# When a mixture of experts orders its side work: batch 7's norm and tables, blanks and puts moved by some tiles

**Trace summary.** How to read it: one execution, slowest core, us unless ns; L and a number is a source line. 1 busy time by engine, 2 the same in 40 slices (tenths; PEclk the granted TensorE clock), 3 DMA queues, 4 the chain that set the end, 5 groups by cost and what they waited for, 6 DMA issues and landing times.

```text
span 984.9 us, 24471 instructions
## 1 busy us (share of the span) xinstructions
PE 947.1 (96%) x7675; PEld 806.4 (82%) x7675; DVE 790.2 (80%) x3077; ACT 724.5 (74%) x2044; POOL 284.0 (29%) x326
## 2 busy tenths in 40 slices
PE   7789899899999999999999999999999999999996
PEld 7689899777777878787878787877778786999996
DVE  8858788778788789789879778978978987776667
ACT  3577567577777777878777878777877777788883
POOL 5657303131111011221312221220100111567553
PEclk9999999999999999999999999999999999999998
DMA  9567556222121121121112112110111113556577
GB/s 242 188 195 242 167 164 189 79 43 45 27 40 38 26 42 39 46 39 45 41 45 39 46 40 45 35 52 25 41 39 26 43 51 107 146 156 205 176 222 214
DMA packets 93695, 90.83 MB, mean 92 GB/s; under 512 B 30272, under 2 KB 69344, under 8 KB 93568
## 3 DMA queue, kind: packets, MB, share of 16 engines
q1 hardware_dynamic: 80496, 68.65, 24.8%
q0 software_dynamic: 8512, 18.50, 7.1%
q10 hardware_dynamic: 4560, 2.12, 0.8%
HBM read 64.75 MB, written 24.48 MB: 91 GB/s over the span
## 4 chain that ended last, share of the span: by engine, by line
PE 83%; DVE 5%; ACT 3%; issue 3%; DMA 3%; POOL 2%; SPq 0%; POOLq 0%; ACTq 0%; DVEq 0%
PE psum L2288 15%; PE psum L2277 14%; PE psum L2234 13%; PE psum L2126 9%; PE psum L2296 7%; PE psum L2077 7%; PE psum L2078 7%; PE psum L2079 7%; POOL x_slots L720 2%; PE psum L2089 1%; PE psum L2099 1%; PE psum L1990 1%; ACT arena L979 1%; ACT arena L858 1%; PE psum L1983 1%
## 5 line engine op out<-in xcount | busy, mean ns | idle before, releaser
L979 ACT ACTIVATE arena<-arena,neg_max 128x512 f32<-128x512 f32 (+3 forms) x512 | 281.2, 556 | 1.6 <-DVE neg_max L1742 1.6
L1742 DVE CUSTOM_DVE_ANT_0 arena<-psum,causal 128x512 f32<-128x512 f32 (+3 forms) x512 | 217.7, 486 | 3.0 <-PE psum L2234 3.0
L987 ACT ACTIVATE arena<-psum 128x512 f32<-128x512 f32 x192 | 107.8, 596 | 140.9 <-PE psum L2277 140.9
L2288 PE MATMUL psum<-arena 128*64 128x512 f32 (+3 forms) x1024 | 152.0, 439 | 0.7 <-DVE arena L1755 0.7
L922 ACT ACTIVATE arena<-psum,b_t 128x256 f32<-128x256 f32 (+1 forms) x332 | 123.3, 452 | 39.0 <-PE psum L2079 33.0
L2277 PE MATMUL psum<-ident,arena 128*128 128x128 f32 x1280 | 150.5, 273 | 1.1 <-ACT arena L979 0.7
L2126 PE MATMUL psum<-w_sb,arena 128*128 x1192 | 147.9, 277 | 0.0
L739 POOL DMA_INDIRECT arena<-y_tiles,y_at x64 | 60.9, 952 | 292.7 <-PE psum L2234 206.9
L2277 PEld LDWEIGHTS psum<-ident,arena 128*128 128x128 f32 x1280 | 141.9, 142 | 1.7 <-ACT arena L979 1.1
L2126 PEld LDWEIGHTS psum<-w_sb,arena 128*128 128x128 f32 x1192 | 141.8, 194 | 0.0
L2288 PEld LDWEIGHTS psum<-arena 128*64 128x64 f32 x1024 | 68.2, 137 | 83.8 <-issue 73.9
(11 more groups left out here) (311 smaller groups left out, 1940.1 us busy)
## 6 DMA issues: line engine op xcount, KB each, us to landing
w_raw<-in_L_ffn_W_dram SPq DMA_DIRECT2D x66, 256.0 KB
arena<-inv_dram SPq DMA_DIRECT2D x128, 128.0 KB, 3.0
xg<-x_slots SPq DMA_DIRECT2D x55, 144.0 KB
arena<-in_L_ffn_W_dram SPq DMA_DIRECT2D x17, 256.0 KB, 2.7
arena<-y_rows SPq DMA_DIRECT2D x16, 256.0 KB, 4.7
y_tiles<-y_sb SPq DMA_DIRECT2D x27, 128.0 KB, 1.8
x_slots<-blank SPq DMA_DIRECT2D x18, 144.0 KB
out_dram<-xs ACTq DMA_DIRECT2D x8, 256.0 KB, 3.4
```

What stands on the lines that cost most here:

```text
L979: ins = act.activation(prob_tile(i, h, t), prob_tile(i, h, t), ACT.Exp, scale=-1.0, bias=neg_max[i % 2][:, h, t:t + 1], accum_out=row_sum[ ...
L987: act.activation(four_turned(g), turned_bank(i, g), ACT.Copy).then_inc(pt_act, 1)
L1742: ins = dve.tensor_tensor_reduce(out=prob_tile(i, h, t), in0=score_tile(t, h), in1=causal[:, SEQ - (t + 1) * P:SEQ], scale=-1.0, scalar=-2 ...
L2288: ins = pe.matmul(RING_C[m, k * P:SEQ], v_sb[i // V_PAIRS % 2][:, k, col:col + DH], probs_t[:, h * 10 * P + PT_COL[k]:h * 10 * P + PT_COL[ ...
```

**Timings so far.**

| what | value |
|---|---|
| median of 3 runs | 982.85 us (982.78 to 984.33) |
| profiled execution | 986.62 us, its span 984.9 us |
| busy | PE 947.1 us (96%), DVE 790.2 (80%), ACT 724.5 (74%), POOL 284.0 (29%) |
| first mixture | up to about 180 us |
| second mixture | its first up matmuls at 824.6 us |
| PE busy in 840 to 860, 880 to 900, 900 to 920 | 18.44, 20.00, 18.55 of 20 us |
| PE busy in 960 to 985 | 17.47 of 25 us |
| PE's longest wait between 100 and 232 us | 2.9 us, transposes of an xg tile for DMA xg<-x_slots |
| the end's chain | scatter y_rows 4.73 us, fetch of y_rows 4.02 us, then sums |

**Task.**

```python
x = x + 0.5 * ffn(layernorm(x))     # top 2 of 8 experts, 128 -> 512 -> 128
x = x + attention(layernorm(x))     # 16 heads of 64, causal
x = x + 0.5 * ffn(layernorm(x))

def ffn(x):
    weights, top_idx, mask = _router(x, Wr, br, top_k=2)
    for e in range(8):
        h = relu(x @ W1[e] + b1[e])
        y = h @ W2[e] + b2[e]
        out = out + y * (weights[:, :, e] * mask[:, :, e])[:, :, None]
```

**Change tried.** In the second mixture: table 1 is ordered at tile 7/8 and written at tile 10 (was 1/2 and 3), batch 7's norm ends at tile 4, its logits are at tile 6 (was 5), its count at 10 (was 8), table 2 is written at tile 16 (was 14). The eight blanks, issued together before tile 21, go out four before tile 19 and four before tile 20, each after the last table is there. Batch 7's eight puts come alone after the results of tile 10, a pair after each of the up matmuls of tiles 12 to 15 (was: singly between the results of tiles 9 to 13); the results after that wait for up matmuls of later tiles, the lag shrinking by a tile every six. Batch 6's third and fourth pair of puts wait for the last step of attention, no longer for up matmuls; three steps of the last sums go ahead of the last result but one. In the first mixture, the pairs of puts from 34 on wait for up matmuls at an even pace: `up_ps` counts two a tile, and the last pair waits for 39 (was 38).

```diff
--- before.py
+++ after.py
@@ -128,6 +128,7 @@
 
     DIRECT = NTS[1] - 2
     assert done_after(BATCH - 2) <= DIRECT
+    BLANK_BEHIND = {TABLES[1][-1][0] - 2: (0, 4), TABLES[1][-1][0] - 1: (4, 4)}
 
     RING, YRING = [5, 3], 12
     BEHIND = 5
@@ -135,7 +136,7 @@
     BLANK_AT = EARLY + 4
     WHOLE_AT, LAST_AT, NORM_AT = 1, 9, NTS[0] - 6
     FETCH_AT, COMBINE_AT = 34, 34
-    LAST_PUT_AT = 9
+    LAST_PUT_AT = 10
 
     ctx = ExitStack()
     with ctx:
@@ -581,6 +582,9 @@
                 row, e = known[f, n]
                 if f == 0 and 0 <= n - BLANK_AT < EXPERTS:
                     blank_ends(0, n - BLANK_AT, 1)
+                if f == 1 and n in BLANK_BEHIND:
+                    sp.wait_ge(tabled, tables(1, len(TABLES[1]) - 1))
+                    blank_ends(1, *BLANK_BEHIND[n])
                 before = last_user(c)
                 if before is None and c >= RING[1]:
                     sp.wait_ge(wt_ps, 8)
@@ -593,8 +597,6 @@
                 if starts_table(f, n):
                     t = table_of(f, n)
                     if t == len(TABLES[f]) - 1:
-                        if f == 1:
-                            blank_ends(1, 0, EXPERTS)
                         sp.wait_ge(blanked[f], 16 * (EXPERTS + 1))
                     if f == 1:
                         for b in TABLES[f][t][2]:
@@ -773,10 +775,8 @@
                     pool.wait_ge(wt_ps, 8)
                 if number_put in range(22, 34, 2):
                     pool.wait_ge(up_ps, 1 + 3 * (number_put - 22) // 2)
-                if number_put in range(34, 40, 2):
-                    pool.wait_ge(up_ps, 17 + 3 * (number_put - 34) // 4)
-                if number_put in range(40, 64, 2):
-                    pool.wait_ge(up_ps, 2 * (EARLY + 2) + 9 * (number_put - 40) // 11)
+                if number_put in range(34, 64, 2):
+                    pool.wait_ge(up_ps, 2 * EARLY + 1 + 8 * (number_put - 34) // 10)
 
             for u in range(U1):
                 pool.wait_ge(routed, u + 1)
@@ -831,12 +831,16 @@
                 if j == 2:
                     pool.wait_ge(z_ps, STEPS - 1)
                 if j == 4:
-                    pool.wait_ge(up_ps, 2 * FIRST[1] + 4)
+                    pool.wait_ge(pt_ps, PT_USES * STEPS)
                 if j == 6:
-                    pool.wait_ge(up_ps, 2 * FIRST[1] + 6)
+                    pool.wait_ge(z_ps, STEPS)
                 put(U1 + 6, j % TOP, j // TOP, x_put[6])
             pool.wait_ge(rows_zeroed, 16 * TOP)
             for n in range(DIRECT):
+                if n > LAST_PUT_AT:
+                    tiles_later = max(0, QT - (n - LAST_PUT_AT - 1) // 6)
+                    if tiles_later > 0:
+                        pool.wait_ge(up_ps, 2 * (FIRST[1] + n + 2 + tiles_later))
                 put_results(n)
                 if n == LAST_PUT_AT + 6:
                     pool.wait_ge(z_ready, STEPS)
@@ -844,8 +848,9 @@
                               allow_small_or_imprecise_dtypes=True).then_inc(last_numbered, 1)
                 if n == LAST_PUT_AT:
                     pool.wait_ge(routed, U1 + 8)
-                for j in range(TOP * QT):
-                    if n == LAST_PUT_AT + max(j // 2, j - 3):
+                    for j in range(TOP * QT):
+                        if j % TOP == 0:
+                            pool.wait_ge(up_ps, 2 * (FIRST[1] + LAST_PUT_AT + 3 + j // TOP))
                         put(U1 + 7, j % TOP, j // TOP, x_put[7])
 
         @block.scalar
@@ -951,9 +956,9 @@
                         high_x(f, n + 1)
                     if n + 2 < NTS[f] and n + 2 not in TURNS[f]:
                         high_w(f, n + 2)
-                    if f == 1 and n == 4:
+                    if f == 1 and n == 5:
                         take_rows(15, AUX)
-                    if f == 1 and n == 8:
+                    if f == 1 and n == 10:
                         take_gates(U1 + 7)
                 if f == 0:
                     take_for_attention(0, RING_A)
@@ -1671,28 +1676,28 @@
                     if f == 0 and n == NORM_AT:
                         finish(work)
                         work = first_norm()
-                    if f == 1 and n == 2:
-                        finish(order_tiles(1, AUX[:, P:]))
-                    if f == 1 and n == 3:
-                        finish(write_second(1, AUX[:, 2 * P:]))
+                    if f == 1 and n == 4:
                         finish(work)
-                    if f == 1 and n == 6:
+                    if f == 1 and n == 7:
                         take_logits(U1 + 7, AUX)
                         work = choose(U1 + 7)
                     if f == 1 and n == 8:
+                        finish(order_tiles(1, AUX[:, P:]))
+                    if f == 1 and n == 10:
+                        finish(write_second(1, AUX[:, 2 * P:]))
                         finish(work)
-                    if f == 1 and n == 9:
+                    if f == 1 and n == 11:
                         work = place_rows(U1 + 7, AUX)
-                    if f == 1 and n == 10:
+                    if f == 1 and n == 12:
                         finish(work)
                         work = seek_tiles(2)
-                    if f == 1 and n == 11:
+                    if f == 1 and n == 13:
                         finish(work)
-                    if f == 1 and n == 12:
+                    if f == 1 and n == 14:
                         finish(compare_tiles(2, AUX))
-                    if f == 1 and n == 13:
+                    if f == 1 and n == 15:
                         finish(order_tiles(2, AUX[:, P:]))
-                    if f == 1 and n == 14:
+                    if f == 1 and n == 16:
                         finish(write_second(2, AUX[:, 2 * P:]))
                     if f == 1 and n == COMBINE_AT:
                         work = combine_all()
@@ -1714,12 +1719,14 @@
                     if n + 2 < NTS[f] and n + 2 not in TURNS[f]:
                         low_w(f, n + 2)
                     go_on(among)
+                if f == 1:
+                    go_on(work, 3)
                 take_y(f, NTS[f] - 2)
                 if f == 0:
                     finish(work)
                     split_for_attention(0)
                 else:
-                    go_on(work, 2)
+                    go_on(work)
                 take_y(f, NTS[f] - 1)
                 if f == 1:
                     finish(work)
@@ -2180,23 +2187,23 @@
                         list_first(2)
                     if n + 1 < NTS[f]:
                         know(f, n + 1)
-                    if f == 1 and n == 1:
+                    if f == 1 and n == 5:
+                        transpose_rows(15, rows_of(U1 + 7), AUX)
+                    if f == 1 and n == 6:
+                        logits(15, AUX, 0)
+                    if f == 1 and n == 7:
+                        pe.wait_ge(logits_taken, U1 + 8)
                         order_tiles(1, AUX[:, P:])
-                    if f == 1 and n == 2:
+                    if f == 1 and n == 9:
                         list_tiles(1, AUX[:, 2 * P:])
-                    if f == 1 and n == 4:
+                    if f == 1 and n == 10:
                         pe.wait_ge(tabled, tables(1, 1))
-                        transpose_rows(15, rows_of(U1 + 7), AUX)
-                    if f == 1 and n == 5:
-                        logits(15, AUX, 0)
-                    if f == 1 and n == 8:
-                        pe.wait_ge(logits_taken, U1 + 8)
                         count(U1 + 7, AUX)
-                    if f == 1 and n == 11:
+                    if f == 1 and n == 13:
                         spread_keys(2, AUX)
-                    if f == 1 and n == 12:
+                    if f == 1 and n == 14:
                         order_tiles(2, AUX[:, P:])
-                    if f == 1 and n == 13:
+                    if f == 1 and n == 15:
                         list_tiles(2, AUX[:, 2 * P:])
                 if f == 0:
                     turn_for_attention(0)
```

**Effect.** Run time went up by 0.55%.

The changed kernel takes 990.02 us (median of 10 runs, 988.77 to 991.21) against 984.07 us (982.78 to 987.52) for the kernel before in the same runs: ratio 1.0055, 95% interval 1.0043 to 1.0067, so 5.4 us longer by the ratio. The profiled execution took 989.46 us, its span is 987.4 us. The profiled execution of before (986.62 us) is one of its longer ones, so the two traces differ by only 2.5 us of span (987.4 against 984.9). The busy times did not move (PE 946.9 us, DVE 790.4, ACT 725.2, POOL 283.6): what moved is where TensorE waits.

What follows compares the result with a forecast made beforehand. TensorE, busy 96% of the span, was taken to bound the kernel: 982.85 - 1.55 + 0.2 - 0.35 + 1.2 = 982.3 us, and thinner transfers made it 982.1, range 979.9 to 984.3.

Steps and rivals of the forecast that it cites:

- Its own worst case: Second mixture: loads of tiles 19 to 21 stall 3.5 us instead of 1.1; first mixture loses 1.2: 984.9 us.
- The step that failed: First mixture: last pair of puts waits for tile 19's up matmuls, last put starts near 108.5, not 107.37: +1.2 us.
- A second step failed: Second mixture: lagging results lie off the path, as the last results' scatter and fetch keep their place: no cost.
- The norm: Second mixture, tiles 2 and 3: moving table 1 off batch 7's norm removes TensorE waits of 0.32 and 1.23: -1.55 us.
- a small new one at tile 10: Second mixture: the moved table 1 work could open a smaller TensorE hole at tile 10: +0.2 us.
- The blanks: Second mixture: blanks spread over tiles 19 and 20 turn tile 21's hole of 1.45 us into about 1.1: -0.35 us.
- The terms that the prediction names for tile 19: Second mixture: table at about 893.7, some 0.9 us reading values, 2.1 us of blanks, 2.12 us for rows; rows near 899.3.

**Why the prediction was wrong.**

It forecast no change (982.1 us, 979.9 to 984.3); the change made the kernel 5.4 us slower, 990.02 against 984.07 us. Its own worst case, 984.9 us, was passed too (the terms it names give 984.7).

**The main cause.** In the first mixture, GpSimd scatters the rows of all 64 "puts", and tile 21 may load its rows only when all have landed. The tile was late before the change (TensorE waited 2.92 us), and the puts ran back to back, 1.26 us each: GpSimd was the path. The new pace makes pairs of puts wait for up matmuls, and GpSimd has no idle time behind such a wait in which to catch up. With the pace as the only change the kernel took 989.81 us against 985.86 (ratio 1.0037, 3.7 us), and TensorE waited 5.13 us; with the old pace back in the changed kernel only 1.7 us of loss were left (ratio 1.0017).

**The step that failed: the pace was put on the right path and priced at a third.** The prediction said that the last pair's wait for the first half of tile 19's up matmuls starts the last put at 108.5 instead of 107.37, and costs that delay, 1.2 us. The last put came at 108.42, and the pace cost 3.7 us. In part the right time was luck: in the changed kernel the earlier pairs made the last put late, through 1.86, 0.38 and 1.14 us of waiting, and the last pair did not wait itself. But the last pair's wait alone, put into the kernel before, cost 3.0 us (986.91 against 984.82). What the step left out:

- The wait depends on both engines' times, and it took one of them from one trace. TensorE reached tile 20 at 104.85 instead of 105.57, and the last put took 1.36 us instead of 0.96. With the 1.05 us of delay that makes a hole of 5.07 us, 2.15 more than before.
- The one trace of before is a long case. From tile 20's transposes to the start of the last put it shows 1.80 us. Two kernels with the same code in the first mixture, the changed one with the old pace, with and without the lag of its results, show 1.04 us; the last pair's wait makes it 3.17, the whole pace 3.57. The holes are 2.92 us, then 2.17 and 2.14, then 4.29, then 5.07 and 5.13.
- The clock. In the kernel after, TensorE's granted clock is 0.50 from 112 to 118 us (that is 1.2 of 2.4 GHz), and tile 22 comes 5.74 us after tile 21. In the traces with holes of 2.17 and 2.14 us the clock stayed at 1.00, and the tile took 3.49 and 3.48 us. So the hole costs itself and then up to 2.3 us of slow matmuls. The profiled execution of before had a slow tile too (5.03 us, granted clock 0.63 and 0.51 in 112 to 116), so against that trace the clock explains only 0.7 us, and with the pace alone it explains nothing (4.76 us).

Together, from tile 20 to tile 22: 11.55 us in the trace of before, 9.25 and 9.22 with the old pace in the changed kernel, 12.91 with the last pair's wait alone, 13.48 with the pace alone, 14.40 in the kernel after. The pace's measured 3.7 us lies between its cost against the trace of before (1.9 us) and against the two short ones (4.2 to 4.3 us).

The windows of the kernel before (busy us of each engine, PEclk, DMA share, GB/s):

```profile
110.00:112.00 2.00, 0.00 (x0) 0.00 (x0) 1.06 (x4) 0.00 (x0) 0.00 (x0) 1.00 0.40 117
112.00:114.00 2.00, 1.91 (x11) 1.92 (x12) 0.83 (x4) 0.48 (x2) 0.00 (x0) 0.63 0.78 232
114.00:116.00 2.00, 2.00 (x11) 2.00 (x11) 0.46 (x2) 1.62 (x5) 0.00 (x0) 0.51 0.81 261
```

of the kernel after:

```profile
110.00:112.00 2.00, 0.00 (x0) 0.00 (x0) 0.34 (x1) 0.00 (x0) 0.00 (x0) 0.91 0.11 37
112.00:114.00 2.00, 0.49 (x3) 0.49 (x4) 0.00 (x0) 0.00 (x0) 0.00 (x0) 0.50 0.50 150
114.00:116.00 2.00, 2.00 (x11) 2.00 (x11) 1.16 (x5) 0.70 (x2) 0.00 (x0) 0.50 0.78 261
116.00:118.00 2.00, 2.00 (x11) 2.00 (x11) 0.13 (x1) 1.62 (x5) 0.00 (x0) 0.50 0.86 269
```

and of the changed kernel with the old pace:

```profile
112.00:114.00 2.00, 2.00 (x20) 2.00 (x19) 1.29 (x5) 1.54 (x5) 0.00 (x0) 1.00 0.93 281
114.00:116.00 2.00, 2.00 (x19) 2.00 (x19) 1.42 (x4) 1.03 (x4) 0.00 (x0) 1.00 0.94 283
```

Two microseconds hold 20 matmuls at full clock and 11 at half. The Trainium skill, page "TensorE: Matmul & The Clock Gate", section "HAM oscillation — how this bites in real kernels", describes this: a wait for DMA lets the engine fall to its low clock, and the next work starts cold. The kernel after agrees: its clock is 0.91 in 110 to 112 us, where TensorE does nothing, and 0.50 when it starts again. In the kernel before the clock was still 1.00 through 110 to 112 us and fell once the matmuls ran again (0.63 in 112 to 114).

**A second step failed: the lag was put at nothing, and it was on the path.** The change makes GpSimd scatter the second mixture's results some tiles later. The prediction called these lagging scatters off the path, because the scatter and fetch of the last result keep their place. It did not look at SyncE. There the first fetch of results waits for earlier scatters, and a tile's load stands behind it in the same program. The lagging scatters moved that fetch from 947.55 to 951.31, and TensorE waited 1.05 us at tile 35; each of the three traces with the lag has such a wait (1.05 to 1.21 us), and none of the five without. With the old pace, taking the lag away brought the ratio from 1.0017 to 0.9992 (983.62 us against 984.82), 2.5 us by these ratios, which come from two chips, with intervals that do not meet; with the new pace 1.0055 became 1.0038, 1.7 us, and there the intervals overlap. The wait explains about 1 us of that. Another 0.3 is in no span: time minus span is 2.0 us in the three profiled kernels with the lag and 1.7 in the five without, why is open. So is what is left.

**The norm was right.** The prediction said that batch 7's norm and table 1 get into each other's way on VectorE, and that parting them removes two waits of TensorE, 1.55 us, for a small new one at tile 10. The two waits went, and one of 0.26 us came at tile 10. At tile 18 the second mixture had gained 1.7 us on its start.

**The blanks were read rightly in kind, and came out with the wrong sign.** The blanks are the blank tiles that SyncE writes behind each expert's rows, now ahead of tiles 19 and 20 instead of 21. The prediction said that tiles 19 and 20 would wait behind the late table and the blanks for 0.8 and 0.3 us, less than the 1.45 us of waiting that tile 21 loses. The table was written at 893.78 (forecast 893.7), and the loads stood behind it as forecast, but the holes were 1.08 and 0.70 us: 1.78 us in place of 1.45. The terms that the prediction names for tile 19 add up to 898.8, and it wrote 899.3, nearer to the 899.85 that came. From tile 18 to tile 21 the kernel after lost 0.63 us against before, where a gain of 0.35 was forecast. With the blanks issued together again that stretch was back at 11.88 us (before 11.91, after 12.54), and the time was 989.19 us (ratio 1.0030), too near to tell. Without pace and lag the kernel with these blanks is level with the one before, 0.9992 (0.9979 to 1.0004).

**What stays open.** The two traces differ by 2.5 us of span, the medians by 5.4 (by the ratio). The profiled run of before took 986.62 us, above its median. The same code of the first mixture took 11.55 us from tile 20 to tile 22 in that trace and 9.25 and 9.22 in the two others, 2.3 us less. That before's shorter runs go the short way is the likely reason for the missing 2.9 us; no trace of such a run of before shows it.

**What to carry to other kernels.**

Before spacing transfers out "to be gentle", look whether the engine that issues them is idle between them: where it runs back to back and a consumer already waits for the last one, a wait put in front of one lengthens the consumer's hole. Price a hole of TensorE with the granted clock behind it, from a row where it happened. Size it from the time between the last transfer and the consumer, and ask whether the one trace at hand is a typical one. When a producer is delayed, look at every issuing engine whose program waits for it: what suffers is what stands behind that wait, here the load of a tile that has nothing to do with the results.

**What the runs showed that was not expected.**

- The clock behind a hole: a wait of 2.14 or 2.17 us left it at 1.00 with 3.48 to 3.49 us to the next tile's transposes; 2.92 and 4.29 us of waiting were followed by 5.03 us, 5.07 by 5.74, 5.13 by 4.76. In these traces the cost does not grow with the hole in order.
- A pace tied to TensorE feeds back: the put that waits for tile 12's up matmuls waited 1.86 us in the kernel after and 3.38 with the pace alone, because TensorE had itself waited for rows, 1.10 and 2.58 us, just ahead of them.
- Time outside the span was 2.0 us with the lag of the results and 1.7 without.
